# A transformer block with adaptive layer norm on one core: prologue on two queues, and two moved splits

## The chip, the cores and the metric

The kernel runs on one core of one Trainium2 chip. The metric is the device time of one execution in microseconds (us), and lower is better. Engines are named as the profile names them: PE (matrix products), DVE (vector), ACT (activations and scaled copies), POOL (elementwise), SP (only issues DMAs). ACT can issue DMAs too; its queue is ACTq, SP's is SPq.

## What is computed

The batch has B = 16 sequences of 256 tokens with 256 channels, 16 heads of 16, and a hidden width of 1024. All is float32.

```
h = adaln(x, cond, Wss1, bss1)            # (1 + s) * layernorm(x) + shift, s and shift from silu(cond) @ Wss + bss
q, k, v = split(h @ Wqkv + bqkv)
w = softmax(q @ k.T / sqrt(16) + attn_mask + attn_bias, padded keys masked)
x = x + (w @ v) @ Wproj + bproj
h2 = adaln(x, cond, Wss2, bss2)
out = x + gelu(h2 @ Wmlp1 + bmlp1) @ Wmlp2 + bmlp2
```

## The kernel before

**Products.** Every large product is made of three passes in a rounded float32 form (fp32r): each operand is split into a high part (rounded) and a low part (the rest), and PE adds high x high, low x high and high x low. So each operand needs a "round" (ACT or DVE) and a "split" (a subtraction on DVE or POOL). Twelve matmuls of 128x256 make q, or k, or v of one sequence.

**Stages.** (1) A prologue, us 0 to 39 of the profile: loads, the modulation table (`modulation(0)`, 16 small matmuls), q, k, v of batch 0, the bias tables (`bias_products`), and q and k of batch 1. (2) Sixteen attention steps, `batch(b)`, one per sequence, each of eight pairs of heads s = 0..7. PE makes the scores of pair s of sequence b and transposes the shifted scores of pair s-3; DVE adds the bias and takes row maxima (`bias_and_max`, one call for each head of the pair), POOL subtracts the maximum (`shift_unit`), ACT takes the exponential. Other work for sequences b-2 to b+3 lies between the pairs. (3) The MLP chunks, one per sequence; the first two (`chunk` 0 and 1) have their first product in the last two attention steps. The first chunk's four gelu parts come after attention: ACT makes `gelu`, DVE rounds it (`gelu_hi`) and subtracts (`gelu_lo`), and PE multiplies by w2 (`mlp_down`).

**Order.** Each engine's program is written out by hand. Engines meet through semaphores: `pe.wait_ge(h_split, 2)` holds PE until DVE has counted `h_split` to 2. An engine is in order, so one that waits holds everything behind it, the DMAs that it issues too.

**q and k through DRAM.** q and k leave the chip's fast memory and come back in another layout: a save `qk_parts<-qk`, then twelve loads `stack<-qk_parts` per sequence (128 KB each, to 16 partitions), of which six (t = 0) hold the heads of pairs 0 to 3 and six (t = 1) those of pairs 4 to 7. For batch 0, SP issues the four saves (`first_saved`, L301) and half of the loads; ACT issues the other half (L210). `scores(0, 0)` waits for all of t = 0.

**Names that the change touches.** `modulation` L1102, `transpose_x` L982, the bias columns L730 and L732, `add_mod_bias` L738 and L742, the first h (L758 to L763), `split_wv` L724 and L726 (high and low part of v's weights, on DVE), `scale_high(1)` L463, `split_scaled(1)` L700, `add_qkv_bias` L747, `k_tiles(1)` (k of batch 1, L973 to L975 into `job_x`), `split_h2(1)` L689 and L693 (high and low part of the second chunk's h), and `split_gelu` L859 and L861. `rstd` L345 is POOL's part of the layer norm.

## Time and profile before

| | |
|---|---|
| median of 3 runs | 565.64 us (564.46 to 568.21) |
| the profiled execution | 567.36 us, of which the span of its instructions is 565.6 us |
| PE busy | 535.2 us (95% of the span) |
| DVE, ACT, POOL busy | 426.6, 313.8, 340.3 us |
| granted TensorE clock, mean | 0.97 |

```profile
PE   3689999999999999999999999998999999999998
...
PEclk9866699999999999999999999999999999999999
```

The two rows cut the span into 40 slices of 14.1 us. A digit is PE's busy share in tenths, or the clock that was granted to it in tenths of full speed.

### The profile page before, as it was taken

To read this page: it belongs to the slowest core of one execution; us is meant where nothing else is said; L and a number is where in the kernel's file an instruction comes from. 1 tells how busy PE (TensorE), PEld (TensorE's weight loads), DVE (VectorE), ACT (ScalarE), POOL (GpSimd) and SP (SyncE) were. 2 spreads that over 40 slices of the span, in tenths; PEclk is the share of its full clock that TensorE was granted. 3 is DMA by queue.
4 is the path that set the end of the run, shared out by engine and by line. 5 is a ranking of instruction groups with operands and counts; after the bars stand their busy time and mean duration, and the time that the engine had idled before them with its cause. 6 is when DMAs were issued, how large, how long until landed. Compare 5 with 4: busy or idle time off the path is not lost.

```text
span 565.6 us, 19337 instructions
## 1 busy us (share of the span) xinstructions
PE 535.2 (95%) x6408; PEld 472.8 (84%) x6408; DVE 426.6 (75%) x1638; ACT 313.8 (55%) x661; POOL 340.3 (60%) x347
## 2 busy tenths in 40 slices
PE   3689999999999999999999999998999999999998
PEld 3688777877878878787787887778999999999998
DVE  3537588988998998998989888767666567665753
ACT  4223577776777776777778777663234322343240
POOL 3617699898898898889999888861111211112100
PEclk9866699999999999999999999999999999999999
DMA  8494558869767776877976766000000000000101
GB/s 309 153 158 95 112 105 178 145 113 175 151 103 159 154 114 143 176 119 156 189 159 98 149 132 111 6 2 20 19 19 19 19 31 25 19 19 19 37 20 38
DMA packets 38893, 56.05 MB, mean 99 GB/s; under 512 B 4743, under 2 KB 31693, under 8 KB 38861
## 3 DMA queue, kind: packets, MB, share of 16 engines
q1 hardware_dynamic: 37904, 54.05, 45.9%
q10 hardware_dynamic: 956, 1.61, 1.4%
q8 instruction: 16, 0.26, 0.2%
q14 instruction: 17, 0.13, 0.1%
HBM read 34.63 MB, written 20.99 MB: 98 GB/s over the span
## 4 chain that ended last, share of the span: by engine, by line
PE 89%; DVE 6%; issue 3%; DMA 1%; ACT 0%; DVEq 0%; POOL 0%; ACTq 0%; POOLq 0%
PE trans_ps L1040 11%; PE attn_ps L1056 10%; PE scores_ps L1024 10%; PE job_y L973 6%; PE attn_ps L973 5%; PE attn_ps L975 5%; PE attn_ps L974 5%; PE job_y L974 4%; PE job_y L975 4%; PE scores_ps L973 4%; PE scores_ps L975 4%; PE scores_ps L974 4%; PE job_y L982 3%; PE job_x L973 2%; DVE shifted L793 2%
## 5 line engine op out<-in xcount | busy, mean ns | idle before, releaser
L350 POOL TENSOR_TENSOR shifted<-shifted,row_max 128x512 f32<-128x512 f32 x256 | 260.9, 1046 | 43.3 <-DVE row_max L793 42.9
L793 DVE CUSTOM_DVE_ANT_0 shifted<-scores_ps,bias 128x256 f32<-128x256 f32 x512 | 186.3, 420 | 42.8 <-PE scores_ps L1024 38.9
L1040 PE MATMUL trans_ps<-ident,shifted 64*128 64x64 f32 x2048 | 88.9, 227 | 4.1 <-issue 2.2
L345 POOL TENSOR_TENSOR ln_rs<-ln_ve,minus_half 128x2 f32<-128x2 f32 x32 | 22.5, 702 | 115.7 <-DVE ln_ve L671 115.7
L1040 PEld LDWEIGHTS trans_ps<-ident,shifted 64*128 64x128 f32 x2048 | 80.5, 142 | 10.3 <-issue 9.9
L500 ACT ACTIVATE probs_t<-trans_ps 128x512 f32<-128x512 f32 x128 | 69.5, 597 | 30.0 <-PE trans_ps L1040 28.9
L500 ACT ACTIVATE more_probs<-trans_ps 128x512 f32<-128x512 f32 x128 | 69.7, 600 | 23.9 <-PE trans_ps L1040 23.8
L452 ACT ACTIVATE hT<-job_y,mod 128x256 f32<-128x256 f32 x32 | 16.3, 563 | 104.5 <-PE job_y L982 104.5
L1024 PE MATMUL scores_ps<-stack 49*128 49x256 f32 x512 | 65.9, 334 | 4.4 <-DVE row_max L793 3.7
L973 PE MATMUL attn_ps<-w_hi,gelu_hi 128*128 128x256 f32 x240 | 68.2, 284 | 1.1 <-DVE gelu_lo L861 1.1
L974 PE MATMUL attn_ps<-w_lo,gelu_hi 128*128 128x256 f32 x240 | 67.0, 279 | 0.0
L975 PE MATMUL attn_ps<-w_hi,gelu_lo 128*128 128x256 f32 x240 | 66.9, 279 | 0.0
L1024 PEld LDWEIGHTS scores_ps<-stack 49*128 49x128 f32 x512 | 40.4, 189 | 27.2 <-issue 19.4
L973 PE MATMUL scores_ps<-hT_hi,w_hi 128*128 128x256 f32 x176 | 49.6, 282 | 0.0
L975 PE MATMUL scores_ps<-hT_hi,w_lo 128*128 128x256 f32 x176 | 49.5, 281 | 0.0
L974 PE MATMUL scores_ps<-hT_lo,w_hi 128*128 128x256 f32 x176 | 49.5, 281 | 0.0
L973 PEld LDWEIGHTS attn_ps<-w_hi,gelu_hi 128*128 128x128 f32 x240 | 45.1, 188 | 1.3 <-issue 1.3
L974 PEld LDWEIGHTS attn_ps<-w_lo,gelu_hi 128*128 128x128 f32 x240 | 45.1, 188 | 0.0
L975 PEld LDWEIGHTS attn_ps<-w_hi,gelu_lo 128*128 128x128 f32 x240 | 45.1, 188 | 0.0
L861 DVE TENSOR_TENSOR gelu_lo<-shifted,gelu_hi 128x512 fp32r<-128x512 f32 x60 | 41.5, 692 | 2.0
L793 DVE DVE_READ_ACCUMULATOR2_ANT row_max<- 128x1 f32 x512 | 42.3, 83 | 0.0
L937 DVE TENSOR_TENSOR result<-attn_ps,tokens 128x512 f32<-128x512 f32 x15 | 10.4, 691 | 39.1 <-PE attn_ps L975 39.1
(179 smaller groups left out, 1294.6 us busy)
## 6 DMA issues: line engine op xcount, KB each, us to landing
stack<-qk_parts SPq DMA_DIRECT2D x186, 128.0 KB
qk_parts<-qk SPq DMA_DIRECT2D x30, 512.0 KB, 6.0
tokens<-in_x_dram SPq DMA_DIRECT2D x16, 256.0 KB, 5.1
out_dram<-result SPq DMA_DIRECT2D x15, 256.0 KB, 2.1
probs_t<-in_L_cond_Wmlp_dram SPq DMA_DIRECT2D x1, 1024.0 KB, 7.9
result<-in_L_cond_Wmlp_dram SPq DMA_DIRECT2D x4, 256.0 KB, 5.5
stack<-pad_scores SPq DMA_DIRECT2D x64, 4.0 KB
qk_parts<-qk SPq DMA_DIRECT2D x4, 256.0 KB, 2.7
```

Of the source, the lines that this page charges most:

```text
L345: pool.tensor_tensor(ln_rs[:], ln_ve[:], minus_half[:], ALU.pow).then_inc(ln_rstd, 1)
L350: pool.tensor_tensor(s, s, row_max[:, u, :].unsqueeze(2).to_broadcast([P, 2, S]), ALU.subtract).then_inc(shift_done, 1)
L500: act.activation(probs_of_pair[p].rearrange("p j t (q r) -> p (j t q) r", r=P)[:, :, 64 * half:64 * half + 64], trans_ps[half][:].rearrang ...
L793: dve.tensor_tensor_reduce(out=shifted[:, u % 8, qt], in0=scores_ps[SCORE_BANKS[u]][:, qt], in1=bias[:, qt], scale=1.0, scalar=-FLT_MAX, o ...
L861: dve.tensor_tensor(g_lo[:, part], gelu[:, part], g_hi[:, part].bitcast(F32), ALU.subtract).then_inc(gelu_split, 1)
L973: pe.matmul(out, l_hi, r_hi, start=(n == 0 and not begun), stop=False)
L974: pe.matmul(out, l_hi, r_lo, start=False, stop=False)
L975: last = pe.matmul(out, l_lo, r_hi, start=False, stop=(n == len(terms) - 1))
L982: last = pe.transpose(job_y[:, c, t * P:(t + 1) * P], xhat[:, t, c * P:(c + 1) * P], ident[:])
L1024: last = pe.matmul(scores_ps[SCORE_BANKS[2 * p + half]][:, qt], stack[rows, p // 4, 0, p % 4, qt * P:(qt + 1) * P], stack[rows, p // 4, 1, ...
L1040: last = pe.transpose(trans_ps[half][:, k, (2 * kt + qt) * 64:(2 * kt + qt + 1) * 64], shifted[rows, 2 * (p % 4) + k, qt, kt * P:(kt + 1) ...
L1056: last = pe.matmul(attn_ps[32 * k:32 * k + 32, g], v_ones[:, kt, h, :], probs_of_pair[h // 2][:, h % 2, kt], start=(kt == 0), stop=(kt == ...
```

## The change

It has three parts.

*Prologue.* On SP, the loads of x of sequences 2 and 3 and of the first piece of w2 move behind the pad rows' DMAs, and partly behind the batch 0 loads. SP saves only q of batch 0; ACT saves k (`save_first`), each half as its queue reaches it. On ACT the padding mask is loaded right behind `cond`; the high part of v's weights is made by ACT and the low part by POOL instead of DVE; `scale_high(1)` stands ahead of ACT's loads. POOL makes the pad rows ahead of `rstd(0)`. On DVE the bias columns and the modulation table are made in one step each, straight from PE's result, and `split_scaled(1)` stands ahead of `add_qkv_bias(0)`. On PE the bias transposes stand in the middle of `modulation(0)`, and `k_tiles(1)` moves from ahead of batch 0 to its pair 2; DVE and ACT split and round that k in pair 3 and not in pair 0, and `v_tiles(1)` waits for the split of q in place of that of k.

*Second chunk's h.* `split_h2(1)` in the last attention step moves from behind both heads' maxima of pair 6 to between them.

*First gelu.* For chunk 0 alone, the high part of gelu is made by ACT (`round_gelu`) and not by DVE.

```diff
@@ sync
+            load_x(2)
             for t in range(2):
-                sp.wait_ge(first_saved[t], 32)
-                load_half(0, t, halves=(0,))
+                save_first(sp, t, Q_LO, q_split)
+            load_first(sp, 0)
+            load_x(3)
+            load_w2(0)
             load_x(4)
@@ gpsimd
+            pool.memset(pad_rows[:, 0], 1.0).then_inc(pad_rows_ready, 1)
+            pool.wait_ge(ld_pad, 16)
+            pool.tensor_scalar(pad_rows[:, 1], pad_keys[:], PAD_SCORE, None, ALU.mult).then_inc(pad_rows_ready, 1)
             rstd(0)
...
             rstd(1)
+            pool.wait_ge(wqkv_rounded, 5)
+            v = slice(2 * H, 3 * H)
+            pool.tensor_tensor(wqkv_lo[:, :, v], wqkv_raw[:, :, v], wqkv_hi[:, :, v].bitcast(F32),
+                               ALU.subtract).then_inc(wqkv_split, 1)
@@ scalar
+            save_first(act, 0, K_HI, k_split)
+            evacuate_v(0, job_x, 0)
+            scale_high(1)
+            save_first(act, 1, K_HI, k_split)
             act.wait_ge(ld_proj, 16)
             round_weights(wproj_raw, wproj_hi[:])
-            evacuate_v(0, job_x, 0)
-            for t in range(2):
-                act.wait_ge(first_saved[t], 32)
-                load_rows(act, 0, t, 1)
-            scale_high(1)
+            load_first(act, 1)
...
+            def round_gelu(j):
+                act.wait_ge(gelu_ready, 2 * j + 2)
+                act.wait_ge(attended, 2 * B)
+                act.activation(gelu_hi[:, 2 * j:2 * j + 2], gelu[:, 2 * j:2 * j + 2], ACT.Copy).then_inc(gelu_rounded, 1)
...
             evacuate_attn(B - 1, 1)
+            round_gelu(0)
+            round_gelu(1)
             gelu_part(0, 2)
+            round_gelu(2)
             gelu_part(0, 3)
+            round_gelu(3)
             gelu_part(1, 0)
@@ vector
-            split_wv()
             dve.wait_ge(ld_bias, 16 * 4)
             dve.tensor_tensor(bias[:], mask_raw[:], bias[:], ALU.add).then_inc(bias_ready, 1)
+            split_scaled(1)
             add_qkv_bias(0, 0, 4, qk_bias_products)
-            split_scaled(1)
...
+                    if s == 6 and chunk == 1:
+                        split_h2(1)
                     bias_and_max(b, 2 * s + 1)
-                    if s == 0 and nxt:
+                    if s == (0 if k_ps is job_y else 3) and nxt:
                         split_k(b + 1, k_ps)
@@ tensor
-            modulation(0, ld_wss1)
-            transpose_x(0)
+            modulation(0, ld_wss1, m1=2)
             pe.wait_ge(ld_rows, 16 * 5)
             pe.wait_ge(qk_rows_ready, 1)
             pe.transpose(scores_ps[2][:, 0, 0:4], qk_rows_apart, ident[0:4, 0:4])
             pe.transpose(scores_ps[2][:, 0, 4:22], bias_rows, ident[0:18, 0:18]).then_inc(cols_transposed, 1)
+            modulation(0, ld_wss1, m0=2)
+            transpose_x(0)
...
             q_tiles(1)
-            pe.wait_ge(v_evacuated, 1)
-            k_tiles(1, job_x)
...
+                    if s == 2 and not prev:
+                        pe.wait_ge(v_evacuated, 1)
+                        k_tiles(1, job_x)
```

How instructions move, at three places. Here line numbers of the changed kernel are its own.

PE's first instructions, before. `siluT` is silu(cond), `job_y` receives the transposed x of batch 0, the two matmuls into `scores_ps` of width 4 and 18 transpose the bias rows, and the last three rows begin q of batch 0.

```order
L1094 MATMUL job_x<-ident,attn_t 128x16 x2
L1102 MATMUL attn_ps<-siluT,shifted 128x16 x8
L982 MATMUL job_y<-ident,xhat 128x128 x4
L1111 MATMUL scores_ps<-ident,attn_t 128x4
L1112 MATMUL scores_ps<-ident,attn_t 128x18
L973 MATMUL scores_ps<-hT_hi,wqkv_hi 128x256
L974 MATMUL scores_ps<-hT_lo,wqkv_hi 128x256
```

The same place of the changed kernel:

```order
L1108 MATMUL job_x<-ident,attn_t 128x16 x2
L1116 MATMUL attn_ps<-siluT,shifted 128x16 x4
L1125 MATMUL scores_ps<-ident,attn_t 128x4
L1126 MATMUL scores_ps<-ident,attn_t 128x18
L1116 MATMUL attn_ps<-siluT,shifted 128x16 x4
L994 MATMUL job_y<-ident,xhat 128x128 x4
L985 MATMUL scores_ps<-hT_hi,wqkv_hi 128x256
L986 MATMUL scores_ps<-hT_lo,wqkv_hi 128x256
```

The bias transposes have moved up from behind the transposed x into the middle of the modulation (the trace counts 16 matmuls for the row of `x8`).

ACT from the last round of k of batch 0 on, before. `L535` rounds k, `L518` rounds Wproj, `L469` evacuates v, `L210` are the loads of batch 0, `L463` is `scale_high(1)`.

```order
L535 ACTIVATE qk<-trans_ps,bias_cols 128x256 [waits k_products]
L518 ACTIVATE wproj_hi<-shifted 128x512 [waits ld_proj]
L469 ACTIVATE v_next<-job_x 128x512 [waits v_products]
L210 DMA stack<-qk_parts 16x2x1024 [waits first_saved0]
L210 DMA stack<-qk_parts 16x2x1024 x2
L210 DMA stack<-qk_parts 16x2x1024 [waits first_saved1]
L210 DMA stack<-qk_parts 16x2x1024 x2
L463 ACTIVATE hT_hi<-job_y,mod 128x256 [waits v_products,x_transposed,h_split]
L463 ACTIVATE hT_hi<-job_y,mod 128x256
```

The same place of the changed kernel:

```order
L546 ACTIVATE qk<-trans_ps,bias_cols 128x256 [waits k_products]
L216 DMA qk_parts<-qk 128x2x256 [waits k_split]
L479 ACTIVATE v_next<-job_x 128x512 [waits v_products]
L473 ACTIVATE hT_hi<-job_y,mod 128x256 [waits v_products,x_transposed,h_split]
L473 ACTIVATE hT_hi<-job_y,mod 128x256
L216 DMA qk_parts<-qk 128x2x256 [waits k_split]
L528 ACTIVATE wproj_hi<-shifted 128x512 [waits ld_proj]
L210 DMA stack<-qk_parts 16x2x1024 [waits first_saved0]
L210 DMA stack<-qk_parts 16x2x1024 x2
L210 DMA stack<-qk_parts 16x2x1024 [waits first_saved1]
L210 DMA stack<-qk_parts 16x2x1024 x2
```

`scale_high(1)` now stands ahead of six loads, and two saves of k have been added, the second of them behind `scale_high(1)`.

DVE around `split_h2(1)` in the last attention step, before. The first rows are head 12's second half and head 13, then come the high and the low part of h, then head 14.

```order
L793 ISA shifted,row_max<-scores_ps0,bias 128x256
L793 ISA row_max 128x1
L793 ISA shifted,row_max<-scores_ps1,bias 128x256
L793 ISA row_max 128x1
L793 ISA shifted,row_max<-scores_ps1,bias 128x256
L793 ISA row_max 128x1
L689 CAST hT_hi<-hT 128x512
L693 TENSOR_TENSOR hT_lo<-hT,hT_hi 128x512
L793 ISA shifted,row_max<-scores_ps2,bias 128x256
```

The same place of the changed kernel:

```order
L805 ISA shifted,row_max<-scores_ps0,bias 128x256
L805 ISA row_max 128x1
L710 CAST hT_hi<-hT 128x512
L714 TENSOR_TENSOR hT_lo<-hT,hT_hi 128x512
L805 ISA shifted,row_max<-scores_ps1,bias 128x256
L805 ISA row_max 128x1
L805 ISA shifted,row_max<-scores_ps1,bias 128x256
L805 ISA row_max 128x1
L805 ISA shifted,row_max<-scores_ps2,bias 128x256
```

The two steps on h have moved ahead of head 13's maxima.

## Rows read from the trace of the kernel before

**Rows 1.** Page: a group of instructions, and DMA issues with us to landing.

```profile
L793 DVE CUSTOM_DVE_ANT_0 shifted<-scores_ps,bias 128x256 f32<-128x256 f32 x512 | 186.3, 420 | 42.8 <-PE scores_ps L1024 38.9
...
qk_parts<-qk SPq DMA_DIRECT2D x4, 256.0 KB, 2.7
```

**Rows 2.** Windows: stretch, its length, busy time by engine, granted clock, DMA share, GB/s.

```profile
0.00:68.00 68.00, 50.69 (x346) 45.99 (x346) 36.46 (x139) 25.16 (x49) 35.13 (x46) 0.75 0.65 161
69.00:340.00 271.00, 264.63 (x3940) 215.44 (x3944) 242.27 (x1112) 199.07 (x405) 246.25 (x245) 1.00 0.74 145
390.00:560.00 170.00, 170.00 (x1453) 170.00 (x1452) 108.15 (x247) 54.63 (x138) 25.29 (x25) 1.00 0.07 23
```

**Rows 3.** Timeline 0 to 17: start, us, engine, what, [idle before <-releaser].

```profile
5.24 0.71 POOL L345 TENSOR_TENSOR ln_rs<-ln_ve,minus_half 128x2 f32<-128x2 f32 x1 [3.72 <-DVE ln_ve L671]
...
6.90 3.60 PE L1102 MATMUL attn_ps<-siluT,shifted 128*128 128x16 f32 x16 [3.27 <-DVE siluT L713]
...
10.12 3.29 POOL L362 TENSOR_TENSOR wqkv_lo<-shifted,wqkv_hi 128x256 fp32r<-128x256 f32 x4 [4.16 <-ACT wqkv_hi L523]
...
10.34 1.09 PE L982 MATMUL job_y<-ident,xhat 128*128 128x128 f32 x4
...
11.80 0.18 DVE L730 COPY bias_cols<-scores_ps 128x22 f32<-128x22 f32 x1 [2.28 <-PE scores_ps L1112]
...
13.62 0.85 POOL L366 TENSOR_SCALAR pad_rows<-pad_keys 16x256 f32<-16x256 uint8 x1
13.79 0.99 DVE L758 TENSOR_SCALAR hT<-job_y,mod 128x256 f32<-128x256 f32 x2
...
15.35 0.69 DVE L763 TENSOR_TENSOR hT_lo<-hT,hT_hi 128x512 fp32r<-128x512 f32 x1
...
16.19 0.55 PE L973 MATMUL scores_ps<-hT_hi,wqkv_hi 128*128 128x256 f32 x1 [4.43 <-DVE hT_lo L763]
```

**Rows 4.** Timeline 22 to 48, same columns.

```profile
22.31 0.62 ACT L518 ACTIVATE wproj_hi<-shifted 128x512 fp32r<-128x512 f32 x1
...
24.67 0.39 PE L973 MATMUL job_x<-wqkv_hi,hT_hi 128*128 128x256 f32 x1 [3.02 <-DVE wqkv_lo L726]
...
30.01 0.84 ACT L463 ACTIVATE hT_hi<-job_y,mod 128x256 fp32r<-128x256 f32 x2 [2.35 <-issue]
...
34.11 0.58 PE L973 MATMUL job_y<-hT_hi,wqkv_hi 128*128 128x256 f32 x1 [1.31 <-DVE hT_lo L700]
...
39.33 0.50 PE L1024 MATMUL scores_ps<-stack 49*128 49x256 f32 x4
39.77 1.96 PE L1102 MATMUL attn_ps<-siluT,more_probs 128*128 128x16 f32 x16
...
47.14 0.50 PE L1024 MATMUL scores_ps<-stack 49*128 49x256 f32 x4 [1.07 <-DVE row_max L793]
```

**Rows 5.** Windows of 3 us, columns as in Rows 2.

```profile
24.00:27.00 3.00, 2.33 (x13) 2.33 (x14) 1.75 (x2) 0.00 (x0) 2.34 (x3) 0.73 0.80 270
...
36.00:39.00 3.00, 3.00 (x16) 3.00 (x16) 0.94 (x3) 0.84 (x2) 0.04 (x1) 0.50 0.99 125
39.00:42.00 3.00, 3.00 (x27) 2.65 (x26) 1.92 (x11) 1.81 (x4) 0.99 (x1) 0.99 0.81 239
```

**Rows 6.** Timeline 366 to 387, last attention step to first MLP product.

```profile
367.24 1.41 DVE L693 TENSOR_TENSOR hT_lo<-hT,hT_hi 128x512 fp32r<-128x512 f32 x1
...
368.80 0.36 PE L973 MATMUL job_y<-hT_hi,w_hi 128*128 128x256 f32 x1 [1.51 <-DVE hT_lo L693]
...
382.58 0.82 ACT L563 ACTIVATE shifted<-job_y,bias_cols 128x256 f32<-128x256 f32 x2
...
386.48 0.36 PE L973 MATMUL attn_ps<-w_hi,gelu_hi 128*128 128x256 f32 x1 [1.12 <-DVE gelu_lo L861]
```

**Rows 7.** DMA issues of 0 to 4: what, queue, count, KB each, us to landing.

```profile
attn_t<-in_cond_dram ACTq DMA_DIRECT2D x1, 16.0 KB, 2.4
...
pad_keys<-in_mask_BxS_bf_dram ACTq DMA_DIRECT2D x1, 4.0 KB, 5.4
```

More of the change, by code:

```diff
@@ L211, in load_rows, with save_first, load_first @@
                               src).then_inc(stack_loaded[t], 16)
+        def save_first(eng, t, x0, split):
+            eng.wait_ge(split, t + 1)
+            eng.dma_start(parts[0, x0:x0 + 2, t].rearrange("x d h n -> (d h) x n"),
+                          qk[:, x0:x0 + 2, t].bitcast(F32)).then_inc(first_saved[t], 16)
+        def load_first(eng, half):
+            for t in range(2):
+                eng.wait_ge(first_saved[t], 32)
+                load_rows(eng, 0, t, half)
         def heads_apart(w, c, half):
@@ L272, in save_side, with load_half @@
                              qk[:, x0:x0 + 2].rearrange("p x j n -> p (x j) n").bitcast(F32)).then_inc(parts_saved, 16)
-            def load_half(b, t, halves=(0, 1)):
-                for half in halves:
+            def load_half(b, t):
+                for half in range(2):
                     load_rows(sp, b, t, half)
@@ L297, in _ @@
             place_pads(0, 1)
-            for j in range(2):
-                for x0, split in ((Q_LO, q_split), (K_HI, k_split)):
-                    sp.wait_ge(split, j + 1)
-                    sp.dma_start(parts[0, x0:x0 + 2, j].rearrange("x d h n -> (d h) x n"),
-                                 qk[:, x0:x0 + 2, j].bitcast(F32)).then_inc(first_saved[j], 16)
+            load_x(2)
             for t in range(2):
-                sp.wait_ge(first_saved[t], 32)
-                load_half(0, t, halves=(0,))
+                save_first(sp, t, Q_LO, q_split)
+            load_first(sp, 0)
+            load_x(3)
+            load_w2(0)
             load_x(4)
@@ L858, in split_gelu @@
                 part = slice(2 * j, 2 * j + 2)
-                dve.tensor_copy(g_hi[:, part], gelu[:, part]).then_inc(gelu_rounded, 1)
+                if not (isinstance(c, int) and c == 0):
+                    dve.tensor_copy(g_hi[:, part], gelu[:, part]).then_inc(gelu_rounded, 1)
                 dve.wait_ge(gelu_rounded, 4 * c + j + 1)
@@ L873, in batch @@
                         split_q(b + 2)
+                    if s == 6 and chunk == 1:
+                        split_h2(1)
                     bias_and_max(b, 2 * s + 1)
-                    if s == 0 and nxt:
+                    if s == (0 if k_ps is job_y else 3) and nxt:
                         split_k(b + 1, k_ps)
@@ L904, in batch @@
                         first_residual(b - 2)
-                    if s == 6 and chunk == 1:
-                        split_h2(1)
                     if s == 7 and prev:
@@ L1003, in v_tiles @@
             def v_tiles(b, ps):
-                if ps is job_y:
+                if isinstance(b, int) and b == 1:
+                    pe.wait_ge(q_split, 4)
+                elif ps is job_y:
                     pe.wait_ge(k_split, 2 * b + 2)
@@ L1095, in _, with modulation @@
             last.then_inc(cond_transposed, 1)
-            def modulation(layer, loaded):
+            def modulation(layer, loaded, m0=0, m1=4):
                 pe.wait_ge(loaded, 16)
-                for m in range(4):
+                for m in range(m0, m1):
                     for c in range(CT):
@@ L1208, in _ @@
             batch(0, prev=False, prev2=False)
-            pe.wait_ge(mod_sum, 2)
+            pe.wait_ge(mod_ready, 4)
             pe.wait_ge(qkv_bias_ready, 2)
```

51 lines of the change are left out of this document (20 added, 31 removed).

## The prediction

> **What bounds the kernel now.** The page's busy shares put PE at 95%, so PE's order decides the end, and what matters is where PE stands idle. The windows show where [rows 2]: from 390 to 560 us PE is busy 170.00 of 170.00; in the thirteen attention steps from 69 to 340 it is busy 264.63 of 271 us; but in the first 68 us only 50.69, at a mean clock of 0.75. So 17.3 of the 30 idle us lie in the first 68, and about 3 more where attention passes into the MLP. The change touches both places and nothing of the steady steps. As PE is full or nearly so afterwards, I take it that a microsecond saved at either place is one saved at the end.
>
> Next the timeline of the first 48 us, for PE's waits: 4.43 us until q of batch 0 may start at 16.19, released by the low part of h [rows 3]; 3.02 us until v may start at 24.67, released by DVE's low part of v's weights; 1.31 us at 34.11, released by `split_scaled(1)`; 1.07 us at 47.14, where the scores of pair 3 wait for row maxima [rows 4]. Last the transition: 1.51 us at 368.80 for the second chunk's low h, 1.12 us at 386.48 for the last low gelu [rows 6].
>
> **The change, part by part.**
>
> *Head of the prologue.* Now the modulation ends at 6.90 + 3.60 = 10.50, the x transposes at 10.34 + 1.09 = 11.43, and only then come the bias transposes, after which DVE begins at 11.80, and first h at 13.79 [rows 3]. So two bias transposes are worth 11.80 - 11.43 = 0.37 us of PE. In the new order modulation, bias and x are through at 11.43 + 0.37 = 11.8; DVE's bias columns lie under PE's second half of the modulation, and its table takes two operations on PE's result, each near the 0.18 of the bias copy, under the x transposes. First h then starts at about 11.95, which is 1.85 earlier. Its three steps now meet POOL's four weight splits, which run from 10.12 to 13.41 [rows 3]. The price of that meeting: the same kind of low part takes 0.69 us alone [rows 3] and 1.41 where POOL is at work [rows 6]. Only the middle step falls under it, as 11.95 + 0.99 = 12.94, so I take 0.15; the bound is 0.7. The term is -1.7 (0 to -1.85). The weights of q and k are split at 13.41, before first h is.
>
> *v's weights.* DVE's two steps go. ACT makes the high part while it waits for w1 or just after: its like, Wproj 128x512, took 0.62 [rows 4], and ACT has nothing due before q of batch 0. POOL makes the low part: four pieces of 128x256 took 3.29, so 128x512 is 1.6 (2.3 if DVE disturbs it). POOL starts after `rstd(1)`, in the new time at about 17, and ends near 18.6 to 19.3. PE reaches v at 24.67 - 3.02 - 1.7 = 19.95. The wait of 3.02 goes. What is late next is nothing nearer than that 0.7 us. But v ran partly at the full clock, since the mean was 0.73 from 24 to 27 [rows 5]: 24 matmuls from 34.11 to 39.33 took 5.22 us at the low level [rows 4], thus twelve take 2.6, against some 2.2 for v. Term: -3.0 + 0.4 = -2.6.
>
> *`scale_high(1)` and `split_scaled(1)`.* ACT stood 2.35 us at L463 behind its six load issues and ended at 30.85; DVE then waited for the bias table first [rows 4]. In the new order both steps are done, from PE's x transposes at about 23, by 25.2, while PE makes the bias products until about 28.3. So q of batch 1 follows without a wait: -1.3.
>
> *`k_tiles(1)` moved.* The same 2.6 us are paid in pair 2 in place of before pair 0: nothing by itself. It covers the 1.07 us at pair 3, and the small one (0.3) before v of batch 1. Against that: x of sequence 3 is now issued behind SP's batch 0 loads, and DVE wants it after pair 0's maxima, ahead of pair 1's. Twelve loads of 128 KB, 1.57 MB, plus 0.26 MB at 125 to 161 GB/s [rows 2, 5] take 11.4 to 14.6 us; they start at about 25, so x lands at 36.5 to 39.5. PE has the scores of pair 2 due at 37, and these need a maximum that comes behind the statistics of x, by my estimate 1.5 us after x has landed (half of it one head's maxima [rows 1]). I take x at 36.6, thus a stall of 1.1. Term: -1.4 + 1.1 = -0.3 (-1.3 to +1.5).
>
> *Saves and loads.* k's first half is saved by ACT at about 20.7, its second only behind `scale_high(1)`, at about 24. With 2.7 us to land [rows 1], t = 0 may be loaded by SP from 23.5 and by ACT, after rounding Wproj (0.62), from 25.2; t = 1 from 26.8. Scores of pair 0 are due at 39.33 - 2.6 - 5.6 = 31.1. Six loads of 0.79 MB at 125 to 161 GB/s are 4.9 to 6.3 us, half of them begun by 24, so t = 0 is in by about 29.5 and hidden. t = 1 is due at 41.
>
> *Transition.* With `split_h2(1)` ahead of head 13's maxima (186.3 us busy over 256 heads, 0.7 us each [rows 1]), PE starts at 368.1: -0.7. Head 13 is then 2.2 us late for POOL; its transposes come behind 1.9 us of other products, and the shift fits. ACT gets four rounds of 0.62, 2.5 us in all. The gelu of (1, 0), which ended at 383.40 [rows 6], ends at 383.40 - 0.7 + 2.4 = 385.1, and PE's x transposes wait for it; DVE's last low part ends near 385.2 in place of 386.3. PE's first w2 product starts at 385.85 in place of 386.48. So the two parts together are worth -0.6 (bounds 0 and -0.9): the gelu part gives back what it takes.
>
> *Sum.* -1.7 - 2.6 - 1.3 - 0.3 - 0.6 = -6.5. Against the profiled execution, 567.36 us (span 565.6 and 1.8 around it), this is 560.9; that execution lies 1.7 above the median of 565.64, and against the median it is 559.1.
>
> **The clock.** I put the net of the clock at nothing, but it is the least certain part. In the rows the granted clock is 0.50 from 36 to 39 and 0.99 from 39 to 42, behind 5.2 us of back-to-back 128x256 products; the 16 modulation matmuls that fell there took 1.96 us, and 3.60 at the head [rows 3 to 5]. In the new order only q's 2.6 us stand ahead of that modulation, so it may cost 1.6 more. On the other side q, k and v of batch 0 now run 7.8 us unbroken. If the clock rises in them as it did at 39, then v and a part of the 5 us of bias products run at 2.4 GHz: up to -3. The Trainium skill (TensorE: Matmul & The Clock Gate, Part 1: The HAM clock gate) says that sustained work raises the array from half to full rate and that an idle stretch drops it; by this rule the closed gap of 3 us is worth more than its length. The trace agrees in that the clock fell at the gap before v and rose behind the run of products.
>
> **The rivals.** *Clock gained*: as above, -3 more, 556.1. For it: the row at 39 to 42. Against: the low level stayed through 13 us of busy PE before that. *Clock or data given back*: +2, 561.1. Either the modulation of batch 0 runs low (+1.6), or POOL waits for the padding mask, which landed 5.4 us after its issue under load, `cond` 2.4 [rows 7]. Issued at 1.2, it lands between 3.6 and 6.6; then 0.85 us, and `rstd(0)` starts at 5.24 or up to 2.2 late, with siluT and PE's modulation behind it. *The two queues bring nothing*: if loads of both queues share the engines so that t = 0 lands only with t = 1, scores start after 25 + 11.4 = 36.4 and not at 31.1; +5, 564. For it: a DMA share of 0.99 at 125 GB/s [rows 5]; against: t = 0 is issued earlier in each queue. The Trainium skill (Trainium Kernel Development and Optimization, Key Constraints) says that DMAs of several engines interleave on the same 16 engines and that several issuers save issue time alone, which speaks for this rival. *Slower*: the low level lasts a whole attention step longer. A step is 271 / 13 = 20.8 us, and twelve matmuls take 2.6 at low and about 1.4 at full level, so up to 0.46 of each low microsecond is lost: +9.6 at least in part, and with PE's other work low too up to +17; 559.1 + 12 = 571. It outweighs the gain from 14 us of longer low level. Against it: nothing in the change makes batch 1 thinner.
>
> **How the numbers follow.** Forecast, 557.7 to 560.5: 0.47. Clock gained: 0.20. Given back: 0.22. Two queues bring nothing: 0.08. Slower: 0.03. The range leaves out the last two and the outer half of the gain: 555.5 to 562.5. Within 1% of 565.64 (5.66 us) is about what a measurement of this kernel can tell from no change, so faster means below 559.98. That takes 0.8 of the forecast (0.38), all of the gain (0.20) and a little of the third (0.04): 0.62. Slower 0.03, same 0.35.
>
> **What would show it.** PE starts q of batch 0 near 14.5, has no wait of over 0.5 us before v or before q of batch 1, and makes its first scores near 31. One wait of about 1 us stands at pair 2 of batch 0, with DVE's statistics of x behind a DMA. The second chunk's first product waits 0.7 less. The forecast is wrong if `rstd(0)` starts after 5.5, if first scores wait for a stack load, or if the windows below 65 us show another mean clock than 0.75.

## The result and the profile after

| | before | after |
|---|---|---|
| median | 565.05 us (4 runs, 563.78 to 568.21) | 558.3 us (4 runs, 556.83 to 562.46) |
| ratio | 1 | 0.9871, 95% interval 0.9832 to 0.9911 |
| profiled execution | 567.36 us, span 565.6 | 559.07 us, span 557.2 |
| PE busy | 535.2 us | 524.9 us |
| windows 0 to 68: PE busy, mean granted clock | 50.69 us, 0.75 | 47.10 us, 0.90 |

The changed kernel is 6.75 us faster by the medians (5.0 to 9.5 by the interval of the ratio). That lies within the forecast (559.1, range 555.5 to 562.5). But the forecast -6.5 was met in part by other terms than its own, as the rows show. Line numbers are those of the changed kernel: `scores` is L1038 (L1024 before), `modulation` L1116 (L1102), the products L985 to L987 (L973 to L975), the low part of the second chunk's h L714 (L693).

Page of the changed kernel: busy time by engine, the chain that ended last, and the costliest group that waits for a DMA.

```profile
PE 524.9 (94%) x6408; PEld 463.3 (83%) x6408; DVE 421.1 (76%) x1632; ACT 316.1 (57%) x666; POOL 340.6 (61%) x348
...
PE 85%; DMA 5%; DVE 4%; issue 3%; ACT 2%; SPq 1%; DVEq 0%; POOL 0%; ACTq 0%
...
L1038 PE MATMUL scores_ps<-stack 49*128 49x256 f32 x512 | 65.4, 331 | 13.3 <-DMA stack<-qk_parts 9.8
```

The wait in the last row is new: scores products stand 9.8 us in all for loads of `stack`. The view of waits, PE, 0 to 75 us (us in total, times, longest), says that these are two:

```profile
PE scores_ps L1038 <- DMA stack<-qk_parts: 9.8, 2, 6.6
PE attn_ps L1116 <- DVE siluT L734: 3.3, 1, 3.3
PE job_x L1108 <- DMA attn_t<-in_cond_dram: 3.1, 1, 3.1
PE scores_ps L985 <- DVE hT_lo L775: 2.9, 1, 2.9
PE scores_ps L1038 <- DVE row_max L805: 1.2, 2, 0.6
```

Windows of the changed kernel, columns as in [rows 2]:

```profile
0.00:68.00 68.00, 47.10 (x452) 41.98 (x456) 39.26 (x171) 31.18 (x62) 41.81 (x54) 0.90 0.75 180
69.00:340.00 271.00, 264.95 (x3952) 215.97 (x3943) 243.72 (x1102) 197.66 (x402) 246.23 (x245) 1.00 0.75 142
15.00:18.00 3.00, 3.00 (x16) 3.00 (x16) 1.33 (x6) 0.94 (x2) 1.94 (x3) 1.00 0.12 39
24.00:27.00 3.00, 1.23 (x11) 1.02 (x9) 1.77 (x6) 0.00 (x0) 2.07 (x3) 1.00 0.87 170
27.00:30.00 3.00, 0.00 (x0) 0.00 (x0) 0.94 (x3) 1.55 (x4) 0.00 (x0) 0.74 1.07 138
36.00:39.00 3.00, 3.00 (x15) 2.75 (x15) 1.97 (x9) 0.00 (x0) 0.46 (x1) 0.50 0.50 148
42.00:45.00 3.00, 2.81 (x36) 2.26 (x36) 2.06 (x14) 2.06 (x5) 2.21 (x3) 0.98 0.01 3
54.00:57.00 3.00, 0.14 (x2) 0.00 (x0) 0.00 (x0) 1.34 (x4) 2.40 (x3) 1.00 1.07 135
```

The steady steps (69 to 340) are as before. A mean of 0.75 over 68 us, with levels of 0.50 and 1.00, makes 34 us at the low level; 0.90 makes 13.6. (In the first 18 us both profiles read 1.00 while the products run at the low level's pace, so both figures leave a part out; see the last section.) The rows of 3 us from 24 on show where it went: full level where it was 0.73 and 0.50 [rows 5], then 3 us with PE idle, and the low level behind them. From 54 to 57 PE is idle a second time.

Timeline of the changed kernel, columns as in [rows 3]. These rows answer to [rows 3] and [rows 4]:

```profile
3.87 0.84 POOL L366 TENSOR_SCALAR pad_rows<-pad_keys 16x256 f32<-16x256 uint8 x1 [1.99 <-DMA pad_keys<-in_mask_BxS_bf_dram]
...
5.03 0.71 POOL L351 TENSOR_TENSOR ln_rs<-ln_ve,minus_half 128x2 f32<-128x2 f32 x1 [0.32 <-DVE ln_ve L692]
...
11.71 0.99 DVE L770 TENSOR_SCALAR hT<-job_y,mod 128x256 f32<-128x256 f32 x2 [0.58 <-PE job_y L994]
...
12.81 0.91 DVE L773 CAST hT_hi<-hT 128x512 fp32r<-128x512 f32 x1
...
14.59 0.55 PE L985 MATMUL scores_ps<-hT_hi,wqkv_hi 128*128 128x256 f32 x1 [2.92 <-DVE hT_lo L775]
...
16.71 1.28 POOL L376 TENSOR_TENSOR wqkv_lo<-shifted,wqkv_hi 128x512 fp32r<-128x512 f32 x1
...
17.93 0.41 PE L985 MATMUL scores_ps<-hT_hi,wqkv_hi 128*128 128x256 f32 x1
...
18.77 0.28 PE L985 MATMUL trans_ps<-hT_hi,wqkv_hi 128*128 128x256 f32 x1
...
19.13 0.28 PE L985 MATMUL job_x<-wqkv_hi,hT_hi 128*128 128x256 f32 x1
...
22.96 4.14 SPq L210 DMA_DIRECT2D stack<-qk_parts  x6
22.97 4.22 ACTq L210 DMA_DIRECT2D stack<-qk_parts  x6
...
31.78 0.80 PE L1038 MATMUL scores_ps<-stack 49*128 49x256 f32 x4 [6.55 <-DMA stack<-qk_parts]
32.51 3.59 PE L1116 MATMUL attn_ps<-siluT,more_probs 128*128 128x16 f32 x16
...
37.03 0.75 DVE L684 BATCH_NORM_STATS2 ln_st<-tokens 128x6 f32<-128x256 f32 x2 [2.69 <-DMA tokens<-in_x_dram]
...
39.62 0.80 PE L1038 MATMUL scores_ps<-stack 49*128 49x256 f32 x4
...
57.38 0.50 PE L1038 MATMUL scores_ps<-stack 49*128 49x256 f32 x4 [3.24 <-DMA stack<-qk_parts]
```

v's weights are ready before PE needs them, and v (19.13) follows k without a wait. In this run of products a matmul goes from 0.41 to 0.28 us; the step is at 18.1, inside k of batch 0 and ahead of v. By 25.23 PE has made everything that it has before the scores, 14.1 us sooner than the 39.33 of the profile before. Of these 14.1 us, 1.6 are the earlier start of q, 3.0 and 1.3 the two waits that are gone, 2.5 the k of batch 1 that moved, and the other 5.7 come nearly all from products that run at the full level. Then PE stands 6.55 us for t = 0. First scores start at 31.78 and not at 39.33 [rows 4]. Batch 1's first scores start at 57.38 after a wait of 3.24; in the profile before they start at 64.28 with none. So 7.55 us are gained at the first scores, and 6.90 at batch 1.

Timeline of the changed kernel at the transition, which answers to [rows 6]:

```profile
358.48 1.41 DVE L714 TENSOR_TENSOR hT_lo<-hT,hT_hi 128x512 fp32r<-128x512 f32 x1
...
360.03 0.35 PE L985 MATMUL job_y<-hT_hi,w_hi 128*128 128x256 f32 x1 [0.45 <-DVE hT_lo L714]
...
362.73 1.93 PE L1070 MATMUL attn_ps<-probs_t,v_ones 128*32 128x256 f32 x32 [0.40 <-DVE attn L818]
```

The wait of 1.51 us is 0.45. A new one of 0.40 comes behind it (head 13 is late), and one of 0.83 before the x transposes, which the first w2 product then follows without any.

### The profile page after: what moved, and what is told of

Same layout as the page of the kernel before. It is cut to its first block, busy times and chain, and to the rows that moved or that the text cites. A ratio compares the mean times of both kernels' runs of the same rounds, so it can differ in the third digit from the quotient of the medians.

```text
span 557.2 us, 19345 instructions
## 1 busy us (share of the span) xinstructions
PE 524.9 (94%) x6408; PEld 463.3 (83%) x6408; DVE 421.1 (76%) x1632; ACT 316.1 (57%) x666; POOL 340.6 (61%) x348
## 4 chain that ended last, share of the span: by engine, by line
PE 85%; DMA 5%; DVE 4%; issue 3%; ACT 2%; SPq 1%; DVEq 0%; POOL 0%; ACTq 0%
PE trans_ps L1054 11%; PE attn_ps L1070 10%; PE scores_ps L1038 10%; PE job_y L985 5%; PE attn_ps L985 5%; PE attn_ps L986 5%; PE attn_ps L987 5%; PE job_y L986 4%; PE job_y L987 4%; PE scores_ps L985 4%; PE scores_ps L987 4%; PE scores_ps L986 4%; PE job_y L994 3%; DMA stack<-qk_parts 2%; DVE shifted L805 2%
## 5 line engine op out<-in xcount | busy, mean ns | idle before, releaser
L1054 PE MATMUL trans_ps<-ident,shifted 64*128 64x64 f32 x2048 | 86.9, 224 | 4.3 <-issue 2.2
L1054 PEld LDWEIGHTS trans_ps<-ident,shifted 64*128 64x128 f32 x2048 | 78.6, 139 | 10.4 <-issue 10.1
L1038 PE MATMUL scores_ps<-stack 49*128 49x256 f32 x512 | 65.4, 331 | 13.3 <-DMA stack<-qk_parts 9.8
L1038 PEld LDWEIGHTS scores_ps<-stack 49*128 49x128 f32 x512 | 40.0, 187 | 35.9 <-issue 27.9
L985 PE MATMUL attn_ps<-w_hi,gelu_hi 128*128 128x256 f32 x240 | 68.3, 284 | 0.0
L987 PE MATMUL attn_ps<-w_hi,gelu_lo 128*128 128x256 f32 x240 | 66.9, 279 | 0.0
L985 PE MATMUL scores_ps<-hT_hi,w_hi 128*128 128x256 f32 x176 | 49.6, 282 | 0.0
L987 PE MATMUL scores_ps<-hT_hi,w_lo 128*128 128x256 f32 x176 | 49.5, 281 | 0.0
L985 PEld LDWEIGHTS attn_ps<-w_hi,gelu_hi 128*128 128x128 f32 x240 | 45.1, 188 | 0.0
L987 PEld LDWEIGHTS attn_ps<-w_hi,gelu_lo 128*128 128x128 f32 x240 | 45.1, 188 | 0.0
```

The source lines that it names most:

```text
L985: pe.matmul(out, l_hi, r_hi, start=(n == 0 and not begun), stop=False)
L987: last = pe.matmul(out, l_lo, r_hi, start=False, stop=(n == len(terms) - 1))
L1038: last = pe.matmul(scores_ps[SCORE_BANKS[2 * p + half]][:, qt], stack[rows, p // 4, 0, p % 4, qt * P:(qt + 1) * P], stack[rows, p // 4, 1, ...
L1054: last = pe.transpose(trans_ps[half][:, k, (2 * kt + qt) * 64:(2 * kt + qt + 1) * 64], shifted[rows, 2 * (p % 4) + k, qt, kt * P:(kt + 1) ...
```

## The experiments

Each kernel is timed against the kernel before on the same chip. Its median there lay between 564.05 and 565.86 us, with 11 to 17 runs each.

| label | median us (runs) | ratio [95%] | mean granted clock |
|---|---|---|---|
| e1_prologue_only | 559.86 (4) | 0.989 [0.9838, 0.9943] | 0.985 |
| e2_transition_only | 565.91 (10) | 0.9984 [0.9941, 1.0027] | 0.972 |
| e3_k_first | 558.21 (6) | 0.9849 [0.9801, 0.9897] | 0.984 |
| e4_hold_t1 | 562.77 (1) | | 0.976 |
| e5_saves_on_sp | 559.84 (4) | 0.9895 [0.9846, 0.9945] | 0.986 |
| e6_fill_wait | 558.68 (8) | 0.9873 [0.9835, 0.9912] | 0.982 |
| e7_no_round_gelu | 558.12 (1) | | 0.985 |
| e8_v_split_on_dve | 562.49 (10) | 0.9958 [0.9927, 0.9989] | 0.977 |
| e9_hold_and_fill | 554.84 (6) | 0.9818 [0.9773, 0.9864] | 0.987 |
| e10_dummy_products | 557.05 (6) | 0.984 [0.9799, 0.9882] | 0.989 |
| e11_t1_on_sp | 555.21 (6) | 0.984 [0.9792, 0.9889] | 0.985 |
| e12_changed_dummy | 559.03 (10) | 0.9895 [0.9863, 0.9927] | 0.992 |

The last column is the mean over the runs of the granted clock of each; it is 0.974 for the kernel before (sixty runs) and 0.986 for the changed one (four).

**How far two traces of one prologue differ.** Each kernel has one trace. e2 has the prologue of the kernel before; e1 and e7 have that of the changed kernel. First scores in e2, e1 and e7:

```profile
37.86 0.58 PE L1035 MATMUL scores_ps<-stack 49*128 49x256 f32 x4
...
32.65 0.80 PE L1033 MATMUL scores_ps<-stack 49*128 49x256 f32 x4 [5.89 <-DMA stack<-qk_parts]
...
30.62 0.80 PE L1033 MATMUL scores_ps<-stack 49*128 49x256 f32 x4 [5.70 <-DMA stack<-qk_parts]
```

So the prologue before gives 39.33 and 37.86, the changed one 31.78, 32.65 and 30.62; batch 1's first scores start at 64.28 and 61.98, and at 57.38, 57.16 and 56.43. The two prologues are clearly apart, but 1 or 2 us between the starts of two single traces show nothing by themselves. A part of the spread is the clock. In e2 the products step to the full pace at 21.03, inside k, while its gap of 3.27 us before v still stands, and v then starts at the low pace (24.70); in the profile before, the first products at full pace come behind the gap, at 24.89. In the changed prologue the step comes at 17.56 (e7), 18.14 and 20.27 (e1).

**The two halves of the change.** e1_prologue_only is the changed kernel with both transition parts undone; e2_transition_only is the kernel before with both added.

> The changed kernel with both parts at the passage to the MLP undone (the second chunk's h behind both maxima again, the first gelu's high part on DVE again). Theory: the prologue carries nearly all of the 6.8 us. The trace of the changed kernel starts batch 1's first scores 6.9 us earlier than before, so this kernel should come out at about -6.0 us, ratio 0.989, and 0.6 us above the changed kernel. Rival, that the passage matters more than its two waits tell: -5 or less, ratio above 0.991.

> The kernel before with only the two parts at the passage to the MLP. Theory: -0.6 us (0.999), which rounds can hardly tell from none; its trace shows it: PE's wait for the second chunk's low h falls from 1.5 to about 0.5, and the wait before the first w2 product goes or becomes a wait of the x transposes for ACT. Rival, that ACT's four roundings give all of it back: 0.

e1 came out at 559.86 (ratio 0.989, as expected), e2 at 565.91, which can't be told from before. The prologue carries nearly all of it. For the transition the traces tell more than the times. From the scores of pair 7 to the first w2 product PE takes 20.53 us before, 19.69 after and 19.69 in e2 (363.45 to 383.14): -0.84. PE's two rows in the trace of e2:

```profile
363.68 1.41 DVE L703 TENSOR_TENSOR hT_lo<-hT,hT_hi 128x512 fp32r<-128x512 f32 x1
365.23 0.36 PE L984 MATMUL job_y<-hT_hi,w_hi 128*128 128x256 f32 x1 [0.45 <-DVE hT_lo L703]
```

**The gelu part alone.** e7_no_round_gelu undoes only `round_gelu`:

```diff
-            round_gelu(0)
-            round_gelu(1)
...
-                if not (isinstance(c, int) and c == 0):
-                    dve.tensor_copy(g_hi[:, part], gelu[:, part]).then_inc(gelu_rounded, 1)
+                dve.tensor_copy(g_hi[:, part], gelu[:, part]).then_inc(gelu_rounded, 1)
```

> The changed kernel with the first gelu's high part made by DVE again. Read from the trace alone: from the second chunk's first product (L985 into job_y) to the first w2 product. It was 17.68 us before (386.48 - 368.80). Theory: the gelu part alone is worth 0 to 0.3 us, so this kernel shows 17.6 to 17.8. Rival, that ACT's roundings bring the first w2 product forward by themselves: 0.5 us or more longer here than in the changed kernel.

The same stretch takes 19.93 us in it, with the wait of 1.12 for `gelu_lo` back. So of the 0.84 us, 0.60 are `split_h2`'s and 0.24 the gelu's. The stretch that the expectation names, from the second chunk's first product (359.11) to the first w2 product (377.25), takes 18.14 us and not 17.6 to 17.8, since the new wait of 0.40 falls into it; in the changed kernel it is 17.91. In e1, which has both waits again, the level fell behind the wait of 1.50 us, and the stretch took 21.99 us against 20.53 in the kernel before: one trace in which closing this wait would be worth more than its length.

**k of batch 1 back ahead of the scores.**

```diff
             q_tiles(1)
+            pe.wait_ge(v_evacuated, 1)
+            k_tiles(1, job_x)
...
-                    if s == 2 and not prev:
-                        pe.wait_ge(v_evacuated, 1)
-                        k_tiles(1, job_x)
```

> The changed kernel with k of batch 1 put back ahead of batch 0's first scores on PE, and its rounding and splitting back in pair 0. Theory: in the changed kernel PE waits 6.6 us there for a stack load, so k's 1.4 to 2.6 us lie in that wait for nothing and the first scores start no later (31.8); k is saved earlier, so that batch 1's loads are no longer late and their wait of 3.2 us goes too. 2 to 5 us faster than the changed kernel, ratio to before about 0.980. Rival, that moving k into pair 2 was a gain as forecast (it covered waits for maxima): this kernel is 1 to 2.6 us slower than the changed one, ratio 0.990 to 0.992.

The wait for t = 0 falls from 6.55 to 4.77 us, first scores are 0.9 later (32.65), and batch 1's first scores start at 56.72 without a wait. A row_max wait of 1.07 is back at pair 3. The median, 558.21, is that of the changed kernel, so neither the expected 2 to 5 us nor the rival's loss came. What is shown is that moving k behind the scores gained nothing that the times can tell: these 2.6 us of products fit the wait for t = 0, and made early they spare batch 1 its own wait. In e3's trace the level is at 0.50 from 45 to 51, where the changed kernel has 1.00, which takes up a part.

**Who issues the saves, and what the loads share.** e5_saves_on_sp puts all four saves on SP; e4_hold_t1 keeps t = 1 back until t = 0 has landed:

```diff
# e5
                 save_first(sp, t, Q_LO, q_split)
+                save_first(sp, t, K_HI, k_split)
...
-            save_first(act, 0, K_HI, k_split)
...
-            save_first(act, 1, K_HI, k_split)
# e4
                 eng.wait_ge(first_saved[t], 32)
+                if t == 1:
+                    eng.wait_ge(stack_loaded[0], 16 * 8)
```

> The changed kernel with all four saves of batch 0 issued by SP again, in the order q, k, q, k. Theory: the second queue saves nothing, as k's first half is split at 18.5 while SP is free from 19.5, and its second half leaves SP at about 21.2, as now from ACT; the first scores start at 31.5 to 32.5, ratio to the kernel before 0.985 to 0.990. Rival, that a queue of its own for k brings the data forward: first scores 1 us or more later than 31.8 and 32.7.

> The changed kernel with the six loads t = 1 of batch 0 held until all of t = 0 have landed. Theory: t = 0 takes 8.5 us because six loads of 128 KB and the last save of k are as much as the DMA engines move at some 140 GB/s; the first scores still start at 31.5 to 32. Rival, that t = 1 shares the engines with t = 0: the first scores start at 28.5 to 30.

With one queue for the saves, first scores start at 31.52, with two at 30.62 to 32.65: no gain from the second queue is to be seen. With t = 1 held, they start at 30.05, still after a wait of 4.37. As starts differ by 2 us without any change, the time of the loads says more: from the issue of the first load of t = 0 to the landing of the last. It is 8.5 us in the changed kernel (22.96 to 31.44), 9.4 in e1 and e7, 9.5 in e3 and 9.0 in e5; with t = 1 held it is 7.8 in e4, 8.1 in e9 and 7.2 in e11. The last piece of it, from the chains of the changed kernel and of e4:

```profile
24.42 7.02 DMA stack<-qk_parts
...
24.90 4.91 DMA stack<-qk_parts
```

So sharing with t = 1 costs t = 0 about 1.5 us (means of 9.1 over five traces and 7.7 over three), and most of the wait is there without it. The saves of the second halves are issued beside these loads too (ACT's at 21.31 in the changed kernel); their part was not tried. In e4 the late t = 1 and x then brought other waits (1.53 us at pair 2) and the low clock until about 56; the one run took 562.77, and one run decides nothing on the time.

**v's weights back on DVE.** They come behind the splits of q and k, so that the gap before v returns at its old length:

```diff
-            pool.tensor_tensor(wqkv_lo[:, :, v], wqkv_raw[:, :, v], wqkv_hi[:, :, v].bitcast(F32),
-                               ALU.subtract).then_inc(wqkv_split, 1)
...
-            act.activation(wqkv_hi[:, :, 2 * H:3 * H], wqkv_raw[:, :, 2 * H:3 * H], ACT.Copy).then_inc(wqkv_rounded, 1)
...
+            dve.tensor_copy(wqkv_hi[:, :, v], wqkv_raw[:, :, v]).then_inc(wqkv_rounded, 1)
+            dve.wait_ge(wqkv_rounded, 5)
+            dve.tensor_tensor(wqkv_lo[:, :, v], wqkv_raw[:, :, v], wqkv_hi[:, :, v].bitcast(F32),
+                              ALU.subtract).then_inc(wqkv_split, 1)
```

> The changed kernel with both parts of v's weights made by DVE again, behind the splits of q and k of batch 0. It brings back the wait of some 3 us before v. Theory: the first scores wait for a stack load anyway, and the six loads t = 0 hang only on k's first half, so these 3 us are mostly hidden: first scores at 31.5 to 33.5, the wait there 1 to 4 us in place of 6.6, time as the changed kernel within 1.5 us. Rival, as in the forecast's sum: 2.6 us or more slower, ratio about 0.992.

Timeline and windows of e8_v_split_on_dve:

```profile
23.24 0.39 PE L985 MATMUL job_x<-wqkv_hi,hT_hi 128*128 128x256 f32 x1 [3.00 <-DVE wqkv_lo L851]
...
32.94 0.80 PE L1038 MATMUL scores_ps<-stack 49*128 49x256 f32 x4 [1.56 <-DMA stack<-qk_parts]
```

```profile
24.00:27.00 3.00, 3.00 (x17) 3.00 (x16) 0.00 (x0) 0.80 (x2) 0.00 (x0) 0.50 0.55 90
```

The wait of 3.00 us is back, and the wait for t = 0 falls by 5.0: first scores come 1.2 us later, at 32.94, which is near the 32.65 of e1, and batch 1's start at 57.31. The loads do not all stay where they were: ACT's go out from 27.33 and not from 22.97, as they stand behind v's evacuation. By position the gap costs about 1 us in this trace. But it is the trace of the fastest of ten runs (558.92). The median is 562.49, 4.2 more than the changed kernel's, and the intervals of the two ratios do not touch, so the expected "within 1.5 us" missed and the rival's ratio of about 0.992 was nearer. The mean clock is 0.977 in place of 0.986. Behind the gap the clock is at 0.50 where the changed kernel has 1.00, even in the fastest run. That the clock makes the 4 us is the likely reading and not shown: no trace of a typical run of e8 was taken, and the edit also gives DVE two more steps and moves ACT's second save of k from 21.31 to 26.86.

**The time against the clock.** Sixty runs of the kernel before lie near one line: their time falls by 3.5 us for each 0.01 of mean granted clock (correlation -0.96; 3.4 without the longest run), from 570.56 us at 0.961 to 560.94 at 0.985. Its profile loses the clock in the first 68 us [rows 2]. If this line held for the changed kernel too, its step from 0.974 to 0.986 would go with 4.1 of its 6.75 us, and 2.6 would be left for the waits. That is an estimate: it carries a line over from one kernel to another, and no experiment sets the clock by itself. The next three work on it through what PE does in the wait, and the last of them does not lie where the line would have it.

**Filling the wait.** e6_fill_wait is e3 with `modulation(1)` and `v_tiles(1)` ahead of the first scores. e10_dummy_products is e3 with 36, e12_changed_dummy the changed kernel with 48 products that nobody reads:

```diff
# e6
+            pe.wait_ge(qkv_bias_sum, 1)
+            modulation(1, ld_wss2)
+            v_tiles(1, job_y)
# e10, e12 (range(48))
+            for n in range(36):
+                pe.matmul(scores_ps[2][:, 1], wqkv_hi[:, 0, 0:P], hT_hi[:, 0], start=True, stop=True)
```

> The changed kernel with k of batch 1 (as in e3), the second modulation and v of batch 1 all ahead of batch 0's first scores on PE. In the changed kernel PE stands 6.6 us there, the clock falls to 0.50 behind that wait, and the second modulation takes 3.6 us in place of 2.0. Theory: at full clock the three take about 1.4 + 2.0 + 1.4 = 4.8 us inside the wait, the first scores start no later than 32.7, and batch 0 has some 5 to 8 us less of PE work behind it: batch 1's first scores at 50 to 54 and not at 57.4, ratio to before 0.975 to 0.980, faster than the changed kernel by 4 to 7 us. Rival, that batch 0 is then held by DVE's maxima or by batch 1's stack loads: 1 to 2 us at most.

> The kernel of e3 with 36 more 128x256 products, whose result nobody reads, behind k of batch 1: they add work and are 4.3 us at full clock, in the wait of 4.8 us for the stack load. Theory: in 35 timed runs of the kernel before, time and mean granted clock lie on one line of some -350 us per 1.0 of clock, so the clock is itself a price: here it stays at 1.00 up to the first scores, the second modulation takes 2.0 and not 3.6 us, the mean clock rises by 0.003 to 0.010 and the time falls by 1 to 3.5 us under e3 (558.2), to 555 to 557. Rival, that the clock only goes along with other waits: no gain, 558 or more.

> The changed kernel as it is, with 48 more 128x256 products, whose result nobody reads, behind q of batch 1: added work of 5.7 us at full clock in the wait of 6.6 us for the stack load, nothing else moved. Theory: of the changed kernel's own price, the fall of the clock behind this wait is a part; here the clock stays at 1.00 past the first scores, the second modulation takes 2.0 and not 3.6 us, but batch 1's first scores wait for their loads in any case (3.2 us at 57.4), so that wait grows and only 0 to 2 us are left of the gain: 556 to 558.5 against 558.3. Rival, that the clock's gain comes through whole: 555 or less.

e6 missed its 4 to 7 us over the changed kernel; 558.68 is within the rival's "1 to 2 us at most". In its trace v waited 2.4 us for DVE's split of q, first scores came at 34.30, five waits for row maxima took 5.2 us, and the clock was at 0.50 until about 60. But that trace is of the longest of its eight runs (562.36; the others 553.43 to 558.83), so why its median is no better than the changed kernel's stays open. The unread products come without gaps. Timeline and windows of e12_changed_dummy:

```profile
31.55 0.50 PE L1038 MATMUL scores_ps<-stack 49*128 49x256 f32 x4
31.98 1.96 PE L1116 MATMUL attn_ps<-siluT,more_probs 128*128 128x16 f32 x16
...
54.38 0.80 PE L1038 MATMUL scores_ps<-stack 49*128 49x256 f32 x4 [3.42 <-DMA stack<-qk_parts]
```

```profile
27.00:30.00 3.00, 3.00 (x28) 3.00 (x27) 0.41 (x2) 1.36 (x3) 0.00 (x0) 1.00 1.00 148
36.00:39.00 3.00, 1.58 (x13) 1.48 (x14) 3.00 (x17) 0.60 (x1) 1.65 (x2) 1.00 0.66 170
54.00:57.00 3.00, 2.62 (x32) 2.07 (x36) 1.68 (x9) 0.94 (x2) 0.83 (x1) 0.50 1.07 138
```

First scores start at 31.55, no earlier than without them, but at full clock: the modulation takes 1.96 us and not 3.59, and batch 1's first scores start 3.0 us earlier. There the wait for a load stands as before and now the clock falls in it. The rows behind it, and the same product in the changed kernel:

```profile
55.96 3.64 PE L1070 MATMUL attn_ps<-probs_t,v_ones 128*32 128x256 f32 x32
...
58.31 1.93 PE L1070 MATMUL attn_ps<-probs_t,v_ones 128*32 128x256 f32 x32
```

By the scores of pair 4 of batch 1 only 0.4 of the 3.0 us are left (65.74 against 66.17), and the median, 559.03, has nothing of it; 556 to 558.5 was expected. By the line of sixty runs the step from 0.986 to 0.992 would have been worth about 2 us, so that line is no price for every hundredth of clock. In e10, where batch 1 does not wait for a load, the median is 557.05 (e3: 558.21), just outside the expected 555 to 557 and inside the spread of both. So a higher mean clock alone buys little here. That it has to fall on a stretch where PE and not DVE or a DMA is the bound fits the rows (from 36 to 39 in e12, DVE is busy 3.00 of 3.00), but was not tried by itself.

**Both: the hold and a fill.** e9_hold_and_fill is e3 with t = 1 held, x of sequence 3 issued between t = 0 and t = 1, and `modulation(1)` in the wait; e11_t1_on_sp issues all of t = 1 from SP:

```diff
+                if t == 1:
+                    eng.wait_ge(stack_loaded[0], 16 * 8)
+                    if half == 0:
+                        load_x(3)
...
+            pe.wait_ge(qkv_bias_sum, 1)
+            modulation(1, ld_wss2)
```

> The kernel of e3 with three more moves: the second modulation also ahead of batch 0's first scores, the loads t = 1 held until t = 0 have landed, and x of sequence 3 issued between the two. Theory: first scores at 30 to 31 as in e4 (32.7 in e3), no wait of DVE for x behind the t = 1 loads, batch 0 shorter by the modulation's 2.0 to 3.6 us, 2 to 4 us under e3, 554 to 556. Rival, that batch 0's pairs 0 to 3 are then held by DVE's maxima (as in e6, 5.2 us of such waits) and its thin stretch keeps the clock low: 557 to 559, as e3 and e6.

> The kernel of e9 with all six loads t = 1 of batch 0 issued by SP, so that ACT, which there stood behind its held loads until t = 0 had landed, rounds q of batch 1 before. In e9 the scores of pair 1 waited 3.7 us for maxima that stood behind this rounding and its split. Theory: that wait falls to about 1, the first scores stay at 30 to 31, 1 to 3 us under e9's 554.8. Rival, that batch 0 is long enough elsewhere (maxima, low clock) to take it up: within 1 us of e9.

Timeline of e9_hold_and_fill:

```profile
30.43 0.79 PE L1041 MATMUL scores_ps<-stack 49*128 49x256 f32 x4 [1.55 <-DMA stack<-qk_parts]
34.94 0.79 PE L1041 MATMUL scores_ps<-stack 49*128 49x256 f32 x4 [3.71 <-DVE row_max L808]
```

e9 has the best median, 554.84 us, as expected, and the best ratio, 0.9818. The modulation now runs at full clock in the wait (1.85 us), and first scores start at 30.43. What is late next is a row maximum, 3.71 us at pair 1 (the trace is of a run of 559.56, one of the two longest of six). In e11 that wait is 1.15 us at most in its profile and batch 1 starts 4.6 us earlier (52.15), yet the medians, 555.21 and 554.84, can't be told apart. Both are below the changed kernel's 558.3, but both intervals, e9's [0.9773, 0.9864] and e11's [0.9792, 0.9889], overlap the changed kernel's [0.9832, 0.9911], so that they are faster than it is likely and not shown. Both beat the kernel before by over 10 us by the medians.

## Why the prediction was right and wrong

**Head of the prologue: right.** -1.7 forecast, q of batch 0 at 14.5; it starts at 14.59, -1.60. The middle step took 0.91 us beside POOL, and 0.43 in the profile before; the forecast had added 0.15 for it.

**v's weights: the gap right, its worth not as reckoned.** The 3.02 us are gone as forecast. But the time that it saved on PE went for the most part into the next wait: e8 puts the gap back and first scores move by 1.2 us, not 2.6. In the times the gap is worth 4.2 us all the same; the sum had 2.6, and had it as PE's own time. That the rest comes by the clock is likely and not shown.

**`scale_high(1)` and `split_scaled(1)`: right in the trace.** q of batch 1 starts with no wait. But these 1.3 us too lie ahead of the wait for t = 0.

**"t = 0 is in by about 29.5 and hidden": the step that failed.** The last load of t = 0 landed at 31.44, and PE was there at 25.2 (31.78 - 6.55). Two terms were mis-sized. The loads were issued from 22.96 on, no later than forecast, but took 8.5 us and not 4.9 to 6.3. Sharing with t = 1 is some 1.5 us of that; with t = 1 held they still took 7.2 to 8.1. And PE was not due at 31.1: with v, bias products and q of batch 1 at full clock (a product each 0.12 us where 0.21 was reckoned), PE came 6 us sooner. Forecast for first scores 31.1, measured 31.78: the number is close by luck, since the loads happened to land near the time at which PE had been reckoned to come. The prediction had named a first scores wait for a stack load as what would make it wrong, and it came.

**`k_tiles(1)` moved: its mechanism missed.** -0.3 forecast, within a range of -1.3 to +1.5. x of sequence 3 was late as reckoned (at 37.03 DVE starts its statistics, 36.6 was assumed), but pair 2 at 39.62 has no wait, as PE was at the low clock and later than reckoned. What was not seen at all: k of batch 1 made later means its save (45.72) and its loads (from 48.82) later, and so batch 1's scores wait 3.24 us. e3, with k ahead, has neither that wait nor a longer time: the move brought nothing that could be measured.

**Saves on two queues.** Nothing forecast, nothing measured (e5). The Trainium skill (Trainium Kernel Development and Optimization, Key Constraints) says that DMAs issued from several engines interleave on the same 16 DMA engines and save only issue time; e5 agrees as far as one trace tells: 31.52 with one queue, 30.62 to 32.65 with two. The rival ("t = 0 lands only with t = 1", first scores at 36.4) fell by its number, but a part of it was true: the 1.5 us by which the held runs are shorter.

**Transition: right, a little undersized.** -0.6 forecast, -0.84 in the trace. `split_h2` gave 0.60 where 0.7 was set, and the gelu part, which was to give back what it takes, gained 0.24. The times of e2 can't tell it from nothing.

**The clock at nothing: wrong.** The prediction said that it would be wrong if the windows showed another mean clock than 0.75; it is 0.90 (0.90 and 0.87 in e1 and e7; 0.80 in e2, whose prologue is the old one). By the line of sixty runs this goes with about -4.1 us, an estimate that e12 speaks against. In the trace it is 5.7 us of PE's way to the first scores, and the wait of 6.55 us for t = 0 took all of it. The rival "clock gained" (-3, chance 0.20) was nearer to the mechanism, but not in its cause: the rise at 18.1 came within q and k, ahead of the place of the old gap, and e2 has such a rise with the gap in place. What the closed gap did is to keep the level, which e2 lost in the gap and the kernel before just behind it. The other half came too: the level fell in the wait for t = 0 and batch 0's modulation took 3.59 us (the 1.6 us of "given back"). The Trainium skill (TensorE: Matmul & The Clock Gate, Part 1: The HAM clock gate) says that sustained work raises the rate and that idle stretches drop it; the rows at 18.1 and from 27 to 33 agree. The padding mask, the other way to give back, was in time: `rstd(0)` starts at 5.03.

**Balance.** Forecast: -6.5 from waits, 0 from the clock. Measured: -6.75 in all. How it divides was not measured; by the line of sixty runs it would be -2.6 and -4.1. The total came out right while the step in its middle, a hidden t = 0, was wrong, so a part of the agreement is luck. Chance for faster by over 1%: 0.62; it is 1.3% faster (0.9 to 1.7 by the interval).

## What to carry to other kernels

Ahead of saying that a removed wait is time saved, ask which DMA the engine meets next and when that DMA was issued: here PE came 14.1 us sooner (25.23 for 39.33) to loads that were issued 3.7 us sooner (22.96 for 26.70). In a start-up phase keep work that depends on nothing late in the wait for the first load, let its own save go out early, and try to hold back the transfers that nobody needs yet (e9 and e11, which do both, have the lowest medians). Where TensorE runs at two clock levels, cost a gap both by its length and by the level of what follows it, and look at several runs: e8's one profile is of a run of 558.92, its median is 562.49, and two traces of one prologue put batch 1's first scores 2.3 us apart.
